# Message passing over a graph: windows of 32 nodes per two tiles, z in two row halves of the array, sums in four column strips, cycles of 20 gathered and 4 picked tiles

## The chip, the cores and the metric

The kernel runs on one core of one Trainium2 chip. Its time is device microseconds of one execution. Engines: PE is TensorE, DVE is VectorE, ACT is ScalarE, POOL is GpSimd, SP is SyncE; all five run their own instruction lists and meet at semaphores.

## The reference

12500 nodes with 48 features, 400000 edges with 32 features each, hidden width 128. The edges come sorted by their destination.

```python
h = jnp.maximum(_layernorm(x, axis=-1), 0.0)
tmp = jnp.concatenate([h[dst], h[src], edge_attr], axis=1)
msg = jax.nn.relu(tmp @ W1 + b1) @ W2 + b2
out = x + jax.ops.segment_sum(msg, dst, num_segments=12500)
```

## The kernel before

The edges are cut into tiles of 128. W1 is split by rows: h[dst] contributes through a table a_table = h @ W1[0:48] + b1, h[src] through b_table = h @ W1[48:96], both held in DRAM, and the edge features through W1[96:128]. A **prologue** computes the layer norm and both tables, and gathers the x rows of 64 early tiles (POOL, L534).

The **main loop** has 95 cycles of 8 steps. A step holds four or three tiles in turn (STEP_TILES), and a window of 48 consecutive nodes covers all destinations of a step. For each step:

- SP (load_edges, load_a) loads the destinations, broadcast over 48 partitions, the edge features, and the 48 rows of a_table that begin at the window's first node (read by a value_load).
- POOL (gather_group, L541 to L548) waits for the step's indices and gathers one row of b_table per edge, one indirect DMA per tile. The indices are copied for POOL by ACT (take_idx, L655), one copy per step, once the sums of eight steps ago are done.
- DVE builds two one-hot matrices of destination against window: make_hot (L996, edges on partitions) and make_hot_t (L1009, nodes on partitions, written above the edge features in lhs; it also sums the degree of each node).
- PE computes z = lhs x rhs, that is a_table's row by the one-hot plus the edge part, with K = 96 (make_z, L1303). DVE adds the gathered rows (add_z, L1018), ACT rectifies (L671).
- PE sums over the edges of each node with the other one-hot (make_sums, L1311). For each pair of steps ACT copies the sums (L675), PE multiplies by W2 and adds degree x b2 (fold, L1318; the scaled b2 comes from ACT, L664), and DVE adds the result into the output in SBUF (add_out, L1031; the two bases are loaded first, L1021).

Beside its 28 gathered tiles, each cycle has one group of four **picked** tiles, whose rows of h are not gathered: PE picks them from a table of h in SBUF, by a one-hot over the key (key_hot on DVE, L1042) in 8 runs of nine matmuls (run_p, L1327; 480 or 400 columns), ACT multiplies the run's parts by a mask (pick, L690, 11 small instructions a tile) and DVE sums them (sum_picked, L1064). Their z, sums and fold follow with the functions that end in _tail. 16 groups of early tiles take the same way in the first cycles, from x rows gathered in the prologue. The output add of a tail (add_out_tail, L1113) has a base loaded right before it.

The order of the work on each engine is written out by hand, in a function cycle per engine: j counts the eight slots of a cycle, each with one of the picked tiles' runs.

Of the kernel before, what the change touches and what calls it, by code (L numbers as in the profile page):

```python
# [5 lines left out]
F32 = mybir.dt.float32  # L6
# [5 lines left out]
ds = bass.ds  # L12
# [4 lines left out]
SLOTS = 4  # L17
ROWS = 8
WIN = 48
EPS = 1e-5  # L20
PAD_NODE = 64
PERIOD = 8
# [13 lines left out]
LEAD = 4  # L36
STEP_TILES = (4, 3)
TWO_STEPS = sum(STEP_TILES)
LEAD_TILES = LEAD // 2 * TWO_STEPS
GATHER_TILES = PERIOD // 2 * TWO_STEPS  # L40
CYCLE_TILES = GATHER_TILES + TILES
CYCLES = 95
EXTRA = 4
EXTRA_TILES = EXTRA // 2 * TWO_STEPS
PAD_TILES = 3
COUNT_PIECES = 16
ALL_TILES = EARLY * TILES + LEAD_TILES + CYCLES * CYCLE_TILES - TILES + EXTRA_TILES


def gnn(nc, x_rows, x_main, x_last, x_t, src_t, src_p, dst_t, dst_n, edge_t, w1, b1, w2, b2, out_t):  # L50
# [5 lines left out]
    cycles = CYCLES  # L56
    groups = EARLY + LEAD + cycles * (PERIOD + 1) - 1 + EXTRA
    true_tiles = n_tiles - PAD_TILES
    n_edges = true_tiles * P
    items = cycles - 1  # L60
    fetched = LEAD + cycles * PERIOD + EXTRA
# [5 lines left out]
    runs = TILES * len(RUN_PARTS)  # L67
# [6 lines left out]
    e_row = 64  # L74
    k_rows = e_row + edge_feat
    h_rows = 2 * feat + 1
    late = 16
    late_groups = late + 2
# [5 lines left out]
    assert hidden == P and 0 < last < P and feat == WIN and k_rows <= P  # L84
    assert chunks * chunk_tiles == node_tiles and chunk_tiles == 2 * units
    assert n_tiles == ALL_TILES and cycles > EARLY + 5
    assert BLOCKS * PARTS >= node_tiles and RUN_PARTS[0] * words <= BANK and runs == PERIOD
    assert PERIOD == 2 * SLOTS == ROWS and LEAD == SLOTS and early_tiles == EARLY_A + EARLY_B + EARLY_C
# [6 lines left out]
    base_row = nc.dram_tensor("base_row", [1, groups], F32).ap()  # L95

    ctx = ExitStack()
    with ctx:
# [10 lines left out]
        gath = sb("gath", [P, SLOTS, TILES, hidden])  # L109
        gath_more = sb("gath_more", [P, 2, TILES, hidden])  # L110
        lhs = sb("lhs", [k_rows, SLOTS, e_cols])
        rhs = sb("rhs", [k_rows, SLOTS, hidden])
        onehot = sb("onehot", [P, SLOTS, TILES, WIN])
        deg = sb("deg", [WIN, SLOTS])
        b2_deg = sb("b2_deg", [e_row + WIN, 2, feat])
        pair_ident = sb("pair_ident", [e_row + WIN, 2 * WIN])
        sums = sb("sums", [P, 2 * WIN])
        sums_p = sb("sums_p", [P, WIN])
        idx = sb("idx", [P, ROWS, TILES], I32)
# [7 lines left out]
        rhs_p = sb("rhs_p", [P, hidden])  # L127
        p_b2_deg = sb("p_b2_deg", [P, feat])
        p_deg = sb("p_deg", [P, 1])
# [13 lines left out]
        iota_gen = sb("iota_gen", [P, gen_cols])  # L143
        iota_part = sb("iota_part", [P, 1])
        base_f = sb("base_f", [1, groups])
        base_i = sb("base_i", [1, groups], I32)
# [12 lines left out]
        gath_late = key_sb[:].rearrange("p a c -> p (a c)")[:, 0:2 * e_cols].rearrange("p (s t h) -> p s t h", s=2, t=TILES)  # L159

        def rows_of(k):
            u = k % ROWS
            return gath[:, u, :, :] if u < SLOTS else (gath_more, gath_late)[(u - SLOTS) // 2][:, u % 2, :, :]
# [4 lines left out]
        dst_bc = nodes[e_row:e_row + WIN, win_at:win_at + SLOTS * e_cols].rearrange("p (s c) -> p s c", s=SLOTS)  # L168
        first_node = nodes[e_row:e_row + WIN, win_at + SLOTS * e_cols:win_at + SLOTS * e_cols + groups]
        bc_at = win_at + SLOTS * e_cols + groups  # L170
        base_bc = nodes[:, bc_at:bc_at + groups]
        early_at = bc_at + groups
        early_a = nodes[:, early_at:early_at + EARLY_A * feat].rearrange("p (t f) -> p t f", f=feat)
        gath_cols = gath[:].rearrange("p s t h -> p (s t h)")
# [37 lines left out]
        p_onehot = part(TILES * WIN).rearrange("p (t w) -> p t w", t=TILES)  # L212
        inside = sq_sb[:].rearrange("p t f -> p (t f)").rearrange("p (b c) -> p b c", b=2)
        gen_z = gath[:, 0, 0, :]
        gen_b = gath[:, 1, 0, :]
        gen_a = gath[:, 2, 0, :]
        gen_zt = gath[:, 3, 0, :]

# [1272 lines left out]
```

## Time and profile before

| | |
|---|---|
| time, median of 3 runs | 4868.43 us (4867.09 to 4872.94) |
| the profiled execution | 4863.53 us, of which the span is 4861.7 us |
| instructions in it | 95063 |
| TensorE's granted clock, mean | 0.844 |
| HBM traffic | 362.58 MB read, 17.04 MB written, 78 GB/s over the span |

The page and the queries follow one profiled execution. A row of the timeline gives start, duration (us), engine, line and operation, out<-in, and in brackets how long the engine had been idle before it and what released it. "remote" means that the releaser could not be found among this core's engines and queues. PE's matmul ends are modelled.

### The profile page before, as it was taken

The page shows a single profiled execution, that of the slowest core. Times are in us where ns is not written, and L with a number is a line of the kernel's source. Part 1 is how long each engine was busy: PE and PEld are TensorE (multiplying, and loading weights), DVE is VectorE, ACT ScalarE, POOL GpSimd, SP SyncE. Part 2 cuts the span into 40 slices and gives each one's busy share as a digit, 9 for nine tenths or more (in the row PEclk, how much of TensorE's full clock was granted, in tenths as well). Part 3 has the DMA queues.
Part 4 walks back from the last instruction along what each step waited for, and adds up shares of the span by engine and source line. Part 5 has one row for each costly group of instructions (what it writes and reads, how often), then busy time and mean ns, then how long its engine had stood idle before and what let it go on. Part 6 is the DMA issues. An engine that isn't in the chain of part 4 may idle for free.

```text
span 4861.7 us, 95063 instructions
## 1 busy us (share of the span) xinstructions
PE 3976.4 (82%) x21992; PEld 3426.1 (70%) x21992; DVE 2555.4 (53%) x5906; ACT 2028.6 (42%) x7414; POOL 2604.2 (54%) x2766
## 2 busy tenths in 40 slices
PE   3588888888888888888888888888888888888887
PEld 3577777777767777776777777777777777777676
DVE  3555555555555555555555555555555555555554
ACT  2344444444444444444444444444444444444443
POOL 5455545555555555555555555555555555555554
PEclk9988887888888888888888888888888888888887
DMA  4522222222222222222222222222222222222223
GB/s 146 133 76 73 73 73 71 78 74 78 73 77 75 76 73 76 73 76 74 77 75 74 75 76 74 74 75 76 77 73 76 73 75 75 76 74 77 72 78 78
DMA packets 286659, 380.48 MB, mean 78 GB/s; under 512 B 90916, under 2 KB 190549, under 8 KB 285542
## 3 DMA queue, kind: packets, MB, share of 16 engines
q1 hardware_dynamic: 198342, 201.58, 14.5%
q0 software_dynamic: 88064, 177.91, 14.5%
q10 hardware_dynamic: 208, 0.49, 0.1%
q8 instruction: 16, 0.26, 0.0%
q14 instruction: 29, 0.24, 0.0%
HBM read 362.58 MB, written 17.04 MB: 78 GB/s over the span
## 4 chain that ended last, share of the span: by engine, by line
another core or an unknown queue 33%; DVE 19%; issue 19%; DVEq 12%; PE 11%; ACT 4%; SPq 1%; DMA 0%; ACTq 0%
DVEq L1021 6%; DVE lhs L1009 6%; PE ps L1327 4%; PE ps L1303 3%; DVE work L1064 2%; PE ps L1311 2%; DVE p_hot L1042 2%; ACT work L690 2%; DVE onehot L996 2%; DVE nodes L1031 2%; DVE gath L1018 1%; DVEq L1110 1%; DVEq L1009 1%; DVE key_sb L1018 1%
## 5 line engine op out<-in xcount | busy, mean ns | idle before, releaser
L1327 PE MATMUL ps<-h_tab,p_hot 128*128 128x480 f32 (+1 forms) x6768 | 1952.6, 431 | 284.8 <-issue 279.1
L546 POOL DMA_INDIRECT gath<-b_table,idx x1344 | 1271.8, 946 | 1153.0 <-ACT idx L655 707.8
L1327 PEld LDWEIGHTS ps<-h_tab,p_hot 128*128 128x128 f32 x6768 | 1450.0, 227 | 501.2 <-issue 377.1
L690 ACT ACTIVATE work<-ps,work 128x80 f32<-128x80 f32 x4136 | 1033.3, 406 | 1744.7 <-remote 1527.4
L1303 PE MATMUL ps<-rhs,lhs 96*128 96x128 f32 x5376 | 927.2, 321 | 280.6 <-issue 156.2
L1303 PEld LDWEIGHTS ps<-rhs,lhs 96*128 96x128 f32 x5376 | 797.8, 223 | 422.2 <-issue 355.6
L1031 DVE TENSOR_TENSOR nodes<-ps,nodes 48x48 f32 x768 | 153.9, 200 | 1640.2 <-remote 1537.8
L546 POOL DMA_INDIRECT gath_more<-b_table,idx x672 | 634.2, 944 | 550.3 <-ACT idx L655 358.2
L546 POOL DMA_INDIRECT key_sb<-b_table,idx x672 | 633.8, 943 | 504.8 <-ACT idx L655 311.4
L1009 DVE TENSOR_SCALAR_CACHE_REDUCE lhs<-nodes 48x512 f32<-48x512 f32 (+1 forms) x768 | 520.2, 677 | 29.0 <-issue 2.2
L1042 DVE TENSOR_TENSOR p_hot<-work,ps 128x1152 fp32r<-128x1152 f32 x376 | 506.6, 1347 | 43.9 <-PE ps L1327 29.7
L1311 PE MATMUL ps<-onehot,gath 128*128 128x48 f32 x2688 | 410.3, 300 | 49.0 <-ACT gath L671 48.8
L1311 PEld LDWEIGHTS ps<-onehot,gath 128*128 128x128 f32 x2688 | 403.4, 227 | 61.4 <-ACT gath L671 61.1
L1064 DVE TENSOR_REDUCE work<-work 128x80 f32<-128x880 f32 x376 | 398.0, 1058 | 0.0
L655 ACT COPY idx<-src_sb 128x4 int32 (+1 forms) x760 | 155.4, 204 | 505.4 <-remote 444.8
L996 DVE TENSOR_TENSOR onehot<-ps,dst_rel 128x192 f32<-128x192 f32 (+1 forms) x768 | 249.9, 325 | 124.5 <-remote 103.3
L671 ACT ACTIVATE gath<-gath 128x512 f32<-128x512 f32 (+1 forms) x384 | 219.7, 572 | 131.9 <-issue 96.8
L664 ACT ACTIVATE b_deg<-b_bc,deg 48x48 f32<-48x48 f32 x768 | 256.6, 334 | 20.0
L1018 DVE TENSOR_TENSOR gath<-ps,gath 128x512 f32<-128x512 f32 (+1 forms) x384 | 239.8, 624 | 37.1 <-issue 28.0
L1317 PEld LDWEIGHTS ps<-sums,w_sb 128*48 128x48 f32 x768 | 68.3, 131 | 244.2 <-issue 136.4
L1311 PE MATMUL ps<-onehot,key_sb 128*128 128x48 f32 x1344 | 210.6, 306 | 26.8 <-ACT key_sb L671 26.7
L1311 PEld LDWEIGHTS ps<-onehot,key_sb 128*128 128x128 f32 x1344 | 209.6, 235 | 29.2 <-ACT key_sb L671 29.0
(138 smaller groups left out, 3005.7 us busy)
## 6 DMA issues: line engine op xcount, KB each, us to landing
nodes<-dst_row SPq DMA_DIRECT2D x494, 96.0 KB
nodes<-dst_row SPq DMA_DIRECT2D x384, 72.0 KB
lhs<-in_edge_t SPq DMA_DIRECT2D x384, 64.0 KB
work<-key_row SPq DMA_DIRECT2D x94, 256.0 KB
gath<-b_table,idx POOLq DMA_INDIRECT x1344
lhs<-in_edge_t SPq DMA_DIRECT2D x384, 48.0 KB
rhs<-a_table SPq DMA_DIRECT2D x768, 24.0 KB
gath_more<-b_table,idx POOLq DMA_INDIRECT x672
```

Of the source, the lines that this page charges most:

```text
L546: pool.indirect_dma_start(rows[:, t, :], None, b_table, bass.IndirectOffsetOnAxis(ap=idx[:, u, t:t + 1], axis=0)).then_inc(gathered[u], 16)
L664: nc.scalar.activation(b2_deg[r:r + WIN, k // 2 % 2, :], b2_bc[0:WIN, :], ACT.Copy, scale=deg[:, u:u + 1]).then_inc(b2_ready, 1)
L690: m = nc.scalar.activation(p_sel[:, t % 2, :, at_j], ps_run[:, q, j * words:(j + 1) * words], ACT.Copy, scale=p_mask[:, at_j, t:t + 1])
L996: nc.vector.tensor_tensor(onehot[:, u, 0:n, :], iota_ps.unsqueeze(1).to_broadcast([P, n, WIN]), dst_rel[:, ds(tile_of(k, it), n)].unsqueez ...
L1009: nc.vector.tensor_scalar(lhs[0:WIN, u, 0:cols], dst_bc[:, u, 0:cols], first_node[:, ds(g, 1)], None, ALU.is_equal, ALU.add, accum_out=deg ...
L1018: nc.vector.tensor_tensor(z, ps_z[:, k % 2, 0:n * P], z, ALU.add).then_inc(z_added, 1)
L1021: bases = [dve.value_load(base_i[0:1, ds(group_of(k - 1 + h, it), 1)], min_val=0, max_val=n_nodes - WIN) for h in range(2)]
L1042: nc.vector.tensor_tensor(p_hot[:, t % 2, :, :], p_key[:, t * P:(t + 1) * P].unsqueeze(1).to_broadcast([P, BLOCKS, P]), key_iota_ps.unsque ...
L1064: nc.vector.tensor_reduce(p_words[:, t, :], p_sel[:, t % 2, :, :], AX.X, ALU.add).then_inc(p_h_ready, 1)
L1303: mm = nc.tensor.matmul(ps_z[:, k % 2, t * P:(t + 1) * P], lhs[:, u, t * P:(t + 1) * P], rhs[:, u, :], start=True, stop=True)
L1311: mm = nc.tensor.matmul(ps_sum[:, k % 2 * WIN:(k % 2 + 1) * WIN], rows_of(k)[:, t, :], onehot[:, u, t, :], start=(t == 0), stop=(t == step ...
L1327: mm = nc.tensor.matmul(ps_run[:, q, 0:m * words].rearrange("p (j w) -> p j w", j=m), p_hot[:, t % 2, i, :], h_tab[:, first:first + BLOCKS ...
```

## The change

The window shrinks from 48 to 32 nodes and covers two tiles instead of a step, so a step of four tiles has two windows ("halves"), each with its own base. A cycle has five steps of four gathered tiles (20 instead of 28) and four picked tiles, at eight run slots; the steps stand at slots 0, 2, 3, 5 and 6. There are 128 cycles instead of 95, so 2560 tiles are gathered (before 2688) and 504 are picked (before 376). The loops are unrolled by two cycles.

z of a step takes four matmuls with K = 64: the two halves lie on partitions 0 to 63 and 64 to 127 of lhs, and write to two banks of PSUM. There is now one z buffer instead of two. Gathered rows are 129 wide with a column of ones, which gives the degree. The sums run over sets: A and B (two steps each), C (the last step of the cycle before, and a picked group) and D (an early group, in early cycles). A set's one-hots, 32 wide, are the stationary side and its rows the moving side, in four strips of 32 columns of the array. The result has nodes on partitions; it is copied by ACT, turned by a transpose on PE (turn_sums), copied again (copy_turned, with the scaling of b2), folded, and added by DVE 32 nodes at a time, with a base loaded ahead of each add. Indices are copied once a cycle for all 20 gathers, and POOL waits once a cycle. In each slot PE does its run first. The edge features and destinations are loaded in two halves, which makes an outermost dimension of 2, and each step reads two bases on SP.

The diff, cut to its core:

```diff
-WIN = 48
+HALF = 2
+STEPS = 5
+BODY = 2
+STEP_AT = (0, 2, 3, 5, 6)
+WIN = 32
-CYCLES = 95
+CYCLES = 128
...
+                sp.dma_start(dst_bc[:, u, :], dst_flat[:, ds(at_m, e_cols)].rearrange("o (h c) -> (o h) c", h=2).unsqueeze(1)
+                             .to_broadcast([2, WIN, half_cols])).then_inc(dst_loaded[u], 16)
+                sp.dma_start(lhs[quad:quad + 2 * edge_feat, u, :], edge_t[:, ds(at_m, e_cols)].rearrange("f (h c) -> h f c", h=2)
+                             ).then_inc(loaded[u], 16)
...
+            def load_a(m, it):
+                u, half = m % SLOTS, group_of(m, 0) * 2
+                for h, row in enumerate((0, P - WIN)):
+                    base = sp.value_load(base_i[0:1, ds(it * (2 * BODY * CYCLE_GROUPS) + half + h, 1)],
+                                         min_val=0, max_val=n_nodes - WIN)
+                    sp.dma_start(rhs[row:row + WIN, u, :], a_table[ds(base, WIN), :]).then_inc(loaded[u], 16)
...
-            def gather_group(k, it):
-                s, u, rows = it * PERIOD + k, k % ROWS, rows_of(k)
-                pool.wait_ge(idx_ready, s + 1)
+            def gather_group(m, it):
+                c, i, rows = m // STEPS, m % STEPS, rows_of(m)
+                for t in range(TILES):
+                    n = i * TILES + t
+                    pool.indirect_dma_start(
+                        rows[:, t, 0:hidden], None, b_table,
+                        bass.IndirectOffsetOnAxis(ap=idx[:, c % BODY, n:n + 1], axis=0)).then_inc(gathered[m % ROWS], 16)
+            def gather_cycle(c, it):
+                pool.wait_ge(idx_ready, cycle_of(c, it) + 1)
...
-            def take_idx(k, it):
-                s, u, n = it * PERIOD + k, k % ROWS, step_tiles(k)
-                act.wait_ge(summed, s - ROWS + 1)
-                nc.scalar.copy(idx[:, u, 0:n], src_sb[:, ds(tile_of(k, it), n)]).then_inc(idx_ready, 1)
+            def take_idx(c, it):
+                act.wait_ge(summed, set_of(c - 1, "C", it) + 1)
+                nc.scalar.copy(idx[:, c % BODY, :], src_sb[:, ds(tile_of(c * STEPS, it), GATHER_TILES)]).then_inc(idx_ready, 1)
...
+            def copy_turned(c, kind, it):
...
+                nc.scalar.activation(b2_deg[0:part, :], b2_bc[0:part, :], ACT.Copy, scale=sums[0:part, hidden:r_cols]
                                      ).then_inc(b2_ready, 1)
+                act.wait_ge(turned, n + 1)
+                nc.scalar.copy(sums_t[:, 0:part], ps_turn[:, 0:part]).then_inc(turn_copied, 1)
...
+                    if j == 1 and c:
+                        copy_turned(c - 1, "B", it)
+                        copy_sums(c, "C", it)
+                        if c + 1 < cycles:
+                            take_idx(c + 1, it)
...
+                for h, row in enumerate((0, P - WIN)):
+                    node = first_node[h * quad:(h + 1) * quad, ds(it * (2 * BODY * CYCLE_GROUPS) + half + h, 1)]
+                    hot = nc.vector.tensor_scalar(lhs[row:row + WIN, u, :], dst_bc[h * quad:(h + 1) * quad, u, :], node, None,
+                                                  ALU.is_equal)
...
+            def add_set(c, kind, it):
+                n = 0
+                for what, m, _ in members(c, kind, 0):
...
+                    for h in range(2):
+                        base = dve.value_load(base_i[0:1, ds(it * (2 * scale) + 2 * group + h, 1)],
+                                              min_val=0, max_val=n_nodes - WIN)
+                        if n == 0:
+                            dve.wait_ge(folded, set_of(c, kind, it) + 1)
+                        if n or c or kind != "A":
+                            dve.wait_ge(out_added, adds_before(c, kind, it) + n)
+                        nc.vector.tensor_tensor(out_sb[:, ds(base, WIN)], ps_out[:, n * WIN:(n + 1) * WIN],
+                                                out_sb[:, ds(base, WIN)], ALU.add).then_inc(out_added, 1)
+                        n += 1
...
+            def make_z(m, it):
+                u = m % SLOTS
+                pe.wait_ge(hott_ready, step_of(m, it) + 1)
+                if m:
+                    pe.wait_ge(z_added, step_of(m - 1, it) + 1)
+                for t in range(HALF):
+                    for h in range(2):
+                        mm = nc.tensor.matmul(ps_z[:, h, t, :], lhs[h * hi:(h + 1) * hi, u, t * P:(t + 1) * P],
+                                              rhs[h * hi:(h + 1) * hi, u, :], start=True, stop=True)
                 mm.then_inc(z_ready, 1)
...
+                pieces = [x for what, m, _ in members(c, kind, 0) for x in halves_of(what, m)]
+                for t in range(HALF):
+                    for q, (hot, r) in enumerate(pieces):
+                        mm = nc.tensor.matmul(ps_sum[q * quad:(q + 1) * quad, :], hot[:, t, :], r[:, t, :],
+                                              start=(t == 0), stop=(t == HALF - 1))
...
+            def turn_sums(c, kind, it):
+                n, part = set_of(c, kind, it), nodes_of(c, kind)
+                pe.wait_ge(sums_copied, n + 1)
+                pe.sem_inc(waited)
+                nc.tensor.transpose(ps_turn[:, 0:part], sums[0:part, 0:hidden], ident[0:part, 0:part]).then_inc(turned, 1)
```

## Rows read from the trace of the kernel before

**Rows 1.** The page, part 1: busy time, share of the span, instructions.
```profile
PE 3976.4 (82%) x21992; PEld 3426.1 (70%) x21992; DVE 2555.4 (53%) x5906; ACT 2028.6 (42%) x7414; POOL 2604.2 (54%) x2766
```

**Rows 2.** The page, part 4: the chain that ended last, by engine.
```profile
another core or an unknown queue 33%; DVE 19%; issue 19%; DVEq 12%; PE 11%; ACT 4%; SPq 1%; DMA 0%; ACTq 0%
```

**Rows 3.** Waits, 2000 to 4000 us: waiter <- releaser: us, times, mean us.
```profile
DVE nodes L1031 <- remote: 793.9, 155, 7.1
ACT work L690 <- remote: 705.1, 142, 7.3
```

**Rows 4.** Timeline of one pair of steps, 3014.9 to 3026 us.
```profile
3014.97 0.94 POOL L546 DMA_INDIRECT gath<-b_table,idx  x1 [4.25 <-ACT idx L655]
...
3016.28 2.22 PE L1327 MATMUL ps<-h_tab,p_hot 128*128 128x480 f32 x9
...
3018.64 0.33 PE L1318 MATMUL ps<-pair_ident,b_deg 112*48 112x96 f32 x2
...
3018.89 1.16 PE L1303 MATMUL ps<-rhs,lhs 96*128 96x128 f32 x8
...
3022.58 0.94 POOL L546 DMA_INDIRECT gath<-b_table,idx  x1 [0.30 <-issue]
...
3025.17 1.06 ACT L690 ACTIVATE work<-ps,work 128x80 f32<-128x80 f32 x4 [5.87 <-remote]
...
3025.25 0.54 DVE L1031 TENSOR_TENSOR nodes<-ps,nodes 48x48 f32 x2 [3.57 <-remote]
```

**Rows 5.** Windows: stretch, us, PE, PEld, DVE, ACT, POOL busy, PEclk, DMA share, GB/s.
```profile
20.00:90.00 70.00, 10.78 (x45) 9.28 (x43) 7.72 (x18) 6.42 (x15) 50.47 (x53) 1.00 0.27 57
95.00:145.00 50.00, 46.77 (x219) 45.45 (x220) 42.20 (x79) 37.06 (x95) 0.00 (x0) 1.00 0.76 223
```

**Rows 6.** Timeline, 155 to 196 us: the first gathers of the loop.
```profile
155.71 0.94 POOL L546 DMA_INDIRECT gath<-b_table,idx  x1 [69.40 <-DMA b_table<-nodes]
...
170.63 1.94 PE L1311 MATMUL ps<-onehot,gath 128*128 128x48 f32 x8 [0.17 <-ACT gath L671]
...
177.21 0.56 DVE L1018 TENSOR_TENSOR gath<-ps,gath 128x384 f32<-128x384 f32 x1 [5.05 <-remote]
...
190.21 0.94 POOL L546 DMA_INDIRECT key_sb<-b_table,idx  x1 [0.30 <-issue]
...
194.71 0.19 ACT L655 COPY idx<-src_sb 128x4 int32<-128x4 int32 x1 [24.14 <-remote]
```

**Rows 7.** Line L1031, 2000 to 4000 us: count, ns min/median/max, first and last start.
```profile
L1031 DVE TENSOR_TENSOR nodes<-ps,nodes x330: 199/200/203, 2009.6 to 3995.3; 48x48 f32 x165
```

**Rows 8.** Instructions by line and form: count, busy us, mean ns, idle before.
```profile
L690 ACT ACTIVATE work<-ps,work 128x80 f32<-128x80 f32 x4136 | 1033.3, 406 | 1744.7 <-remote 1527.4 <-PE ps L1327 122.7 <-issue 94.0
L1042 DVE TENSOR_TENSOR p_hot<-work,ps 128x1152 fp32r<-128x1152 f32 x376 | 506.6, 1347 | 43.9 <-PE ps L1327 29.7 <-issue 6.5 <-remote 4.7
...
L1064 DVE TENSOR_REDUCE work<-work 128x80 f32<-128x880 f32 x376 | 398.0, 1058 | 0.0
L1009 DVE TENSOR_SCALAR_CACHE_REDUCE lhs<-nodes 48x512 f32<-48x512 f32 x384 | 285.8, 744 | 16.3 <-issue 2.2
...
L1018 DVE TENSOR_TENSOR gath<-ps,gath 128x512 f32<-128x512 f32 x192 | 132.8, 692 | 3.1
...
L996 DVE TENSOR_TENSOR onehot<-ps,dst_rel 128x144 f32<-128x144 f32 x384 | 115.7, 301 | 18.9 <-remote 12.3 <-PE ps L1311 4.8 <-issue 1.5
...
L932 DVE TENSOR_SCALAR sq_sb<-dst_rel 128x196 f32<-128x196 f32 x8 | 2.0, 245 | 0.0
```

**Rows 9.** Timeline of DVE, 3014.07 us: an add behind another.
```profile
3014.07 0.20 DVE L1113 TENSOR_TENSOR nodes<-ps,nodes 48x48 f32 x1 [0.76 <-DVE nodes L1031]
```

**Rows 10.** Windows of the loop, columns as above: the granted clock.
```profile
3003.00:3007.00 4.00, 4.00 (x17) 3.72 (x17) 3.81 (x8) 2.60 (x11) 3.05 (x4) 0.50 0.39 115
3016.00:3020.00 4.00, 4.00 (x28) 3.32 (x26) 3.84 (x12) 1.79 (x7) 2.96 (x3) 1.00 0.33 86
```

**Rows 11.** The page, part 3: a DMA queue, packets, MB, share of 16 engines' span.
```profile
q1 hardware_dynamic: 198342, 201.58, 14.5%
```

More of the change, by code:

```diff
@@ new lines, in cycle @@
+            def cycle(c, it):
+                for i in range(STEPS):
+                    m = (c + 1) * STEPS + i
+                    if m < fetched:
+                        load_edges(m, it)
+                        load_a(m, it)
+                    if i == 0 and has_early(c):
+                        load_tail(c - 1, BODY, it, place_e(c - 1, it), c == 1)
+                    if i == (3 if has_early(c) else 0) and has_tail(c):
+                        load_tail(p_group(c - 1, 0), BODY * CYCLE_GROUPS, it, place_p(c - 1, it))
+                    if i == STEPS - 1 and has_runs(c + 1):
@@ L569, in _ @@
+            gather_cycle(0, 0)
+            gather_cycle(1, 0)
+            with pool.Fori(0, (cycles - BODY) // BODY) as it:
+                gather_cycle(2, it)
+                gather_cycle(3, it)
             pool.wait_ge(flag_ready, 1)
@@ L747, in cycle @@
                         keep_early(c, it)
-                    if j == 6 and not first:
+                    if j == 6 and has_tail(c):
                         rectify_tail(place_p(c - 1, it))
+                    if j == 7:
+                        if has_early(c):
+                            copy_turned(c, "D", it)
+                        copy_sums(c, "B", it)
             keep_words(3)
@@ L1122, in cycle @@
+            def cycle(c, it):
+                for j in range(RUNS):
+                    i = in_steps(j)
+                    m = None if i is None else c * STEPS + i
+                    if m is not None:
+                        add_z(m, it)
+                    if j == 0 and has_tail(c):
                         sum_picked(2, c - 1, it)
-                    if j == 1 and not final:
+                    if j == 1 and has_runs(c):
                         key_hot(1, c, it)
-                    if j == 2 and not first:
+                    if j == 2 and has_tail(c):
@@ L1413, in _ @@
                 cycle(2, it)
+                cycle(3, it)
             cycle(EARLY, 0)
             cycle(EARLY + 1, 0)
-            with pe.Fori(0, cycles - 3 - EARLY) as it:
+            with pe.Fori(0, (cycles - 6 - EARLY) // BODY) as it:
                 cycle(EARLY + 2, it)
-            cycle(cycles - 1, 0, final=True)
-            for k in range(fetched, fetched + 3):
-                if k == fetched:
-                    make_z(k - 1, 0)
-                make_sums(k - 3, 0)
-                if k % 2 == 0:
-                    fold(k - 3, 0)
-                if k == fetched:
-                    fold_tail(place_p(items - 1, 0))
+                cycle(EARLY + 3, it)
@@ L1428, in _ @@
+            for c in range(cycles - 4, cycles):
+                cycle(c, 0)
+            make_sums(cycles, "C", 0)
+            turn_sums(cycles - 1, "B", 0)
+            fold(cycles - 1, "B", 0)
+            turn_sums(cycles, "C", 0)
+            fold(cycles, "C", 0)
             pe.wait_ge(flag_ready, 1)
```

918 lines of the change are left out of this document (424 added, 494 removed).

## The prediction

> **What bounds the kernel now.** I read the page from its top, then went into one stretch of the steady loop. By busy shares no engine is full: PE 82%, DVE 53%, ACT 42%, POOL 54% [rows 1]. The chain that ended last says why: its largest entry, 33%, is "another core or an unknown queue" [rows 2]. There is only one core, so the releaser is one that the profile cannot name. The waits, grouped by who is released, show two names between 2000 and 4000 us: DVE's output adds (155 times 7.1 us on average) and ACT's picks (142 times 7.3 us), both "remote" [rows 3]. Both wait for TensorE, so the next view is the timeline of one pair of steps [rows 4]. POOL starts seven gathers at 3014.97; the last is issued at 3022.58 and ends at 3023.52. PE's run of nine matmuls ends at 3018.50 (3016.28 + 2.22) and its fold at 3018.97. The consumers of these two, ACT's pick and DVE's add, start only at 3025.17 and 3025.25, together, 1.65 us after the last issue ended. So what PE had finished reached the others more than 6 us late, and then at once.
>
> I read this as: while POOL's gathers are in flight, PE's signals to ACT and DVE are mostly held, and the end of the burst lets them go. The prologue holds a longer burst to test that on. 28 gathers run from 155.71 to 191.15 (190.21 + 0.94); PE's sums of 170.63 end at 172.57, and ACT's index copy that needs them starts at 194.71, 22.1 us later and 3.56 us after the burst [rows 6]. It is not airtight: DVE's add at 177.21 in the same rows got a PE signal in the middle of that burst. How much leaks I take from two stretches of the prologue [rows 5]: between 20 and 90 us, mostly under a burst of 64 gathers, PE did 45 matmul records in 70 us (0.64 per us); between 95 and 145, with no gather, 219 in 50 us (4.38 per us). The ratio is 0.15. Some of the first stretch may have lacked work, so 0.15 is rough.
>
> Hence the loop's pace now: 330 adds are 165 pairs of steps between 2009.6 and 3995.3 [rows 7], 1985.7/164 = 12.1 us a pair. That is 8.6 us of burst (3014.97 to 3023.52), 1.65 of hold, and nearly 2 us in which ACT finishes its picks, copies indices and restarts POOL. A cycle of four pairs moves 32 tiles in 48.4 us, and 384 pairs are 4646 of the 4863.5 us of the profiled execution, against whose time the sum is made (it lies 0.1% under the median of 4868.4). The rest, 217 us, is prologue (to 194.71) [rows 6] and end (22 us).
>
> **The change, part by part.** *Gathers.* 2560 instead of 2688, 128 fewer. At today's spacing, (3022.58 - 3014.97)/6 = 1.27 us [rows 4], POOL saves 162 us. But they now come as one burst of 20 a cycle, since gather_cycle waits once for one index copy: 19 x 1.27 + 0.94 = 25.1 us. Hold behind it: 1.65 us [rows 4], or 3.56 [rows 6]; I take 1.65, as the loop's bursts are the nearer case, and keep 3.56 for the range.
>
> *What can run under a burst.* take_idx(c+1) stands in ACT's slot 1, behind copy_sums(C), so burst c+1 starts in slot 1 of cycle c. What PE signalled before the hold serves slots 1 and 2, perhaps 3. After that each slot needs a PE signal: run_p waits for the picks of two runs ago, make_z now waits for the add of the step before (one z buffer, no longer two), turn_sums, fold and add_set follow each other. So the rest of the cycle, slots 3 to 7 and 0, 1 of the next, to the next index copy, mostly follows the release. I price it by DVE's list in order, since DVE takes part in each slot [rows 8]:
> add_z 4 x 0.69 = 2.8; key_hot 3 x 1.35 = 4.0; sum_picked 2 x 1.06 = 2.1; make_hot 4 x 0.30 = 1.2 (128 elements, by the 144-element form); make_hot_t 4 x 2 = 8 halves of 32 x 256 at 0.25 (a plain compare of 196 columns, L932) to 0.37 (half of L1009's 0.744), 0.26 taken as the accumulate is gone, 2.1; the tail's hots by the same forms, 0.8.
> Three add_sets of four adds: an add is 0.20, but each has its own value_load behind the add before it. Where one stands so today (L1113), 0.76 us lie between [rows 9]; two adds under loads done ahead take 0.54 [rows 4]. I take 0.95 for three adds of a set and 0.2 for the first: 3 x 3.05 = 9.1; low end 12 x 0.2 = 2.4.
> Sum 22.1 us, low 15.4. Between them PE and ACT own what DVE waits for: z and sums 1 us each (L1303's eight took 1.16 [rows 4]), four small ACT copies at 0.25 (L690: 1033.3/4136 [rows 8]): 3.1 us. Chain 25.2, low 18.5. Leak under the burst: 0.15 x 23.3 us (26.75 less the first 3.5, in which signals pass) = 3.4 us done early. Left: **21.8 us**, low 15.1; without leak 25.2.
>
> *TensorE.* 128 more picked tiles are 128 x 2 runs, at most 2.22 us each, 568 us of PE in the whole kernel. z in two row halves takes at most what it does today (1.16 for eight) and at best half; sums, transposes and folds about 4 us in the stretch. After the release PE owes five runs (11.1), five z's (4), the tail (1.1) and that 4: 20 us beside DVE's 25, hidden at full clock. Granted clock was 0.50 in one 4 us window and 1.00 in another, with 17 and 28 matmuls done, a factor of 1.65 [rows 10]: at 1.2 GHz all through, 33 us, not hidden (a rival).
> *ACT.* 768 scalings of b2 go, 382 come; the new picked tiles add 128 x 11 x 0.25 = 352 us in the whole kernel; each cycle has 44 picks as before, paced by the runs. Index copies fall from 768 to 128: that shortening is real, but what it shortens (a 0.2 us copy per step [rows 6]) is small beside the hold.
> *SP.* Four DMAs and two value_loads a step (three and one before). Loads are issued a cycle ahead (load_edges behind z_ready of five steps back, load_a behind it), with over 20 us to land: nothing; without that cover a step's loads would add their landing to make_hot_t.
> One thing could move this. Queue q1 moved 198342 packets in 14.5% of 16 engines' span, 57 ns each [rows 11]; no row shows on which engines. The Trainium skill ("DMA: Bandwidth & Descriptors", Rules for kernel authors) says that an access pattern whose outermost dimension is below 16 confines the DMA to at most that many engines. The new dst and edge loads have 2 outermost. By that rule 64 packets a step queue on either engine, an estimate of 3.6 us; if the last gather landed behind one such step each cycle, the sum would rise by 126 x 3.6 = 457 us. The sum goes without it.
>
> **Sum.** Cycle: 25.1 + 1.65 + 21.8 = **48.5 us** for 24 tiles, where 48.4 us carried 32. Start: both first bursts (40 gathers) run from 155.71 to about 207.8 (39 x 1.27 + 0.94 + 1.65); cycle 0 and two slots at free pace 35; then 126 cycles x 48.5 = 6111; the last chain 22; the early items' sets, 16 x about 3 us (two adds and a transpose), 48; the end as now, 22. Together **6445 us**. Own range: cycle 25.1 + 1.65 + 15.1 = 41.8 gives 5602; 25.1 + 3.56 + 25.2 = 53.9 gives 7126.
>
> **The rivals.** *Signals pass between the gathers, faster.* If a burst of 20 in the loop does not hold PE's signals (or passes over 0.69 of them), the engines' own work sets the pace. DVE's whole cycle is then the bound: 5 add_z 3.5, 4 key_hot 5.4, 4 sum_picked 4.2, hots 5, 12 adds in three sets 9.1, small ones 2: 29, with waits about 33 us; 335 + 126 x 33 = 4493. It decides at a cycle of (4863.5 - 335)/126 = 35.9 us, that is 9.1 us of chain left after the release. For it speaks the add at 177.21; against it the 22 us of the long burst [rows 6] and the 155 adds that wait 7.1 us [rows 3].
> *Partial passage.* At a share of 0.3 to 0.6 in place of 0.15, the chain left is 25.2 - 23.3 x share, 18.2 to 11.2 us, and the time 6000 to 5120; near 5560. For it speaks that 0.15 comes from a stretch that may have lacked work.
> *Half clock.* PE rests in the burst and its list after the release runs at the lower level: 33 - 3.4 = 29.6 us, cycle 56.3, 7429. For it speaks that PE's clock does fall in the loop [rows 10]; against it, that it was 1.00 in both prologue stretches, in one of which PE did little [rows 5].
> *The change does little*, since burst shape does not matter and tiles per cycle cancel: within 0.2%, hardly.
>
> **How the numbers follow.** Main forecast 0.64; faster 0.16; partial passage 0.11; half clock 0.07; no change 0.02. Without the faster rival and the unchanged case 0.82 is left: the range runs from partial passage's 5100 to half clock's 7450, and takes in the main case's own 5602 to 7126. A difference under about 0.2% could not be told from none here. Faster 0.16, same 0.02, slower 0.82.
>
> **What would show it.** Right: in the timeline of after, POOL issues 20 gathers in about 25 us, then stands idle for about 20; in the second half of a burst DVE and ACT show "remote" idle of 10 us or more that ends within 2 us of the last landing; POOL busy near 40%; DVE busy in the 20 us after it, with add gaps of 0.7 to 0.8 us. Wrong: PE-fed pieces on ACT and DVE run evenly under the burst, no idle over 3 us, cycle at 33; or POOL's idle is ended by something other than the index copy; or PE shows a granted clock near 0.5 behind each burst.

## The result and the profile after

The changed kernel takes 7450.6 us (median of 10) against 4867.8 us of the kernel before: ratio 1.530, interval 1.528 to 1.533. The forecast had the direction, but its value, 6445 us, was 13% short, and the median lies at the very end of its range (7450), 0.6 us beyond it. One of the ten executions took 8956.9 us; the other nine lie between 7430.95 and 7467.10 us, with a median of 7447.95. The profiled execution took 7438.2 us, its span 7436.0.

Part 1 of the page after (busy time, share, instructions), which answers to [rows 1], and part 4, the chain that ended last, to [rows 2]:

```profile
PE 4401.2 (59%) x24448; PEld 3186.8 (43%) x24448; DVE 2823.4 (38%) x6642; ACT 2117.7 (28%) x7946; POOL 2490.0 (33%) x2636
...
another core or an unknown queue 36%; issue 17%; PE 13%; SPq 12%; DVE 8%; DVEq 8%; DMA 6%; ACT 1%; ACTq 0%
```

Every engine's share fell: the span grew by 2574 us, PE's busy time by 425 and DVE's by 268, so most of the growth is waiting. The largest entry of the chain is still the releaser that the profile cannot name, and two entries are new: SP's queue (12%, before 1%) and DMA (6%, before 0%).

The length of a cycle comes from the index copies, one a cycle (line L670, 2000 to 4000 us: count, ns, first and last start):

```profile
L670 ACT COPY idx<-src_sb x36: 210/211/213, 2019.5 to 3982.1; 128x20 int32 x36
```

1962.6/35 = 56.1 us for 24 tiles; the forecast said 48.5. One such cycle in the timeline of the changed kernel, from one burst of gathers to the next (the columns of [rows 4]):

```profile
3027.85 0.94 POOL L559 DMA_INDIRECT gath<-b_table,idx  x1 [30.45 <-ACT idx L670]
...
3030.48 0.38 PE L1348 MATMUL ps<-ident,b_deg 128*48 128x128 f32 x2
...
3035.10 0.34 PE L1305 MATMUL ps<-rhs,lhs 64*128 64x128 f32 x1 [1.17 <-issue]
...
3036.55 0.37 PE L1305 MATMUL ps<-rhs,lhs 64*128 64x128 f32 x1 [1.11 <-issue]
...
3037.95 0.37 PE L1373 MATMUL ps<-ident,p_h 128*48 128x128 f32 x1 [1.04 <-issue]
...
3051.61 0.94 POOL L559 DMA_INDIRECT early_c<-b_table,idx  x1 [0.30 <-issue]
...
3056.43 0.33 ACT L691 ACTIVATE b_deg<-b_bc,sums 128x48 f32<-128x48 f32 x1 [23.80 <-remote]
3056.51 0.18 DVE L1047 TENSOR_TENSOR nodes<-ps,nodes 48x32 f32 x1 [23.49 <-remote]
...
3060.38 3.30 PE L1359 MATMUL ps<-h_tab,p_hot 128*128 128x400 f32 x9
...
3072.35 1.35 DVE L1058 TENSOR_TENSOR p_hot<-work,ps 128x1152 fp32r<-128x1152 f32 x1 [3.34 <-DMA work<-key_row]
...
3073.76 3.74 PE L1359 MATMUL ps<-h_tab,p_hot 128*128 128x480 f32 x9 [2.77 <-DVE p_hot L1058]
...
3081.29 0.21 ACT L670 COPY idx<-src_sb 128x20 int32 x1
...
3082.28 0.98 POOL L559 DMA_INDIRECT gath<-b_table,idx  x1 [29.74 <-ACT idx L670]
```

Twenty gathers take from 3027.85 to 3052.55, 24.7 us. PE's fold ends at 3030.86, and the add that needs it starts at 3056.51, 25.7 us later: ACT and DVE stand still for more than 23 us. PE itself is slowed as well: behind 3033 its matmuls come mostly one by one, 1.4 us apart or more. The release comes 3.9 us after the last issue ended (1.65 us in [rows 4], 3.56 in [rows 6]). From there to the index copy it is 24.9 us, the copy takes 0.2, and POOL starts 0.8 us after it. The same cycle in windows (columns as in [rows 5, 10]):

```profile
3027.80:3033.00 5.20, 5.20 (x48) 3.91 (x47) 5.02 (x13) 2.98 (x12) 3.93 (x5) 1.00 0.19 53
3033.00:3056.40 23.40, 7.41 (x20) 3.60 (x17) 0.01 (x1) 0.00 (x0) 14.97 (x16) 0.57 0.20 52
3056.40:3063.60 7.20, 4.68 (x14) 3.64 (x14) 4.81 (x11) 4.11 (x17) 0.00 (x0) 0.51 0.07 23
3063.60:3073.60 10.00, 7.39 (x63) 5.88 (x62) 5.09 (x13) 4.22 (x17) 0.00 (x0) 1.00 0.22 54
3073.60:3078.00 4.40, 4.24 (x17) 3.33 (x17) 2.62 (x9) 1.18 (x5) 0.00 (x0) 0.61 0.19 47
3078.00:3082.00 4.00, 3.64 (x35) 2.90 (x32) 3.92 (x7) 3.25 (x15) 0.00 (x0) 1.00 0.10 28
```

The second row is the loss: in 23.4 us DVE and ACT do nothing, and PE has 20 matmul records, against 48 in the 5.2 us before. The granted clock drops to 0.57 in that stretch, stays at 0.51 in the 7.2 us behind the release, and dips again (0.61) behind PE's wait for a key.

The waits of 2000 to 6000 us (us, times, longest), which answer to [rows 3]:

```profile
POOL gath L559 <- ACT idx L670: 2249.6, 72, 33.9
ACT b_deg L691 <- remote: 1664.8, 71, 24.1
DVE nodes L1047 <- remote: 1650.2, 71, 23.8
...
DVE nodes L1047 <- DVE nodes L1047: 357.4, 561, 0.7
...
DVE p_hot L1058 <- DMA work<-key_row: 250.6, 72, 4.2
```

Each cycle has one remote wait of 23 us on ACT and on DVE. Two smaller ones follow behind the release: some eight gaps of 0.64 us between output adds (357.4/561), 5.0 us a cycle, and 3.5 us for the key load. The key's is the only load in the whole list.

### The profile page after: what moved, and what is told of

Same layout as the page of the kernel before. It is cut to its first block, busy times and chain, and to the rows that moved or that the text cites. A ratio compares the mean times of both kernels' runs of the same rounds, so it can differ in the third digit from the quotient of the medians.

```text
span 7436.0 us, 109657 instructions
## 1 busy us (share of the span) xinstructions
PE 4401.2 (59%) x24448; PEld 3186.8 (43%) x24448; DVE 2823.4 (38%) x6642; ACT 2117.7 (28%) x7946; POOL 2490.0 (33%) x2636
## 3 DMA queue, kind: packets, MB, share of 16 engines
q0 software_dynamic: 83968, 169.51, 8.8%
## 4 chain that ended last, share of the span: by engine, by line
another core or an unknown queue 36%; issue 17%; PE 13%; SPq 12%; DVE 8%; DVEq 8%; DMA 6%; ACT 1%; ACTq 0%
PE ps L1359 7%; DVEq L1041 6%; DMA work<-key_row 5%; SPq L432 4%; PE ps L1305 3%; SPq L434 3%; DVE lhs L1025 2%; SPq L392 2%; SPq L390 2%; DVE work L1079 1%; DVE nodes L1047 1%; PE ps L1347 1%; DVE gath L1033 1%; DVE onehot L1012 1%
## 5 line engine op out<-in xcount | busy, mean ns | idle before, releaser
L1359 PE MATMUL ps<-h_tab,p_hot 128*128 128x480 f32 (+1 forms) x9072 | 2785.9, 450 | 988.8 <-issue 661.7
L1359 PEld LDWEIGHTS ps<-h_tab,p_hot 128*128 128x128 f32 x9072 | 2048.1, 237 | 1574.1 <-issue 1067.7
L1047 DVE TENSOR_TENSOR nodes<-ps,nodes 48x32 f32 x1564 | 285.7, 183 | 3490.2 <-remote 2769.4
L705 ACT ACTIVATE work<-ps,work 128x80 f32<-128x80 f32 x5544 | 1386.9, 414 | 161.9 <-DVE work L1072 110.3
L1305 PE MATMUL ps<-rhs,lhs 64*128 64x128 f32 x5120 | 639.2, 329 | 1040.1 <-issue 642.2
L1305 PEld LDWEIGHTS ps<-rhs,lhs 64*128 64x128 f32 x5120 | 459.0, 215 | 1252.3 <-issue 1000.9
L675 ACT ACTIVATE gath<-gath 128x512 f32<-128x512 f32 x384 | 242.5, 632 | 1643.5 <-DVE gath L1033 1536.8
L559 POOL DMA_INDIRECT early_c<-b_table,idx x512 | 483.0, 943 | 176.2 <-issue 155.7
L1025 DVE TENSOR_SCALAR lhs<-nodes 32x256 f32<-32x256 f32 x1280 | 459.4, 359 | 29.9
L1033 DVE TENSOR_TENSOR gath<-ps,gath 128x512 f32<-128x512 f32 x384 | 264.6, 689 | 288.8 <-issue 172.1
```

The costliest lines, as they stand in the source:

```text
L559: pool.indirect_dma_start(rows[:, t, 0:hidden], None, b_table, bass.IndirectOffsetOnAxis(ap=idx[:, c % BODY, n:n + 1], axis=0)).then_inc(g ...
L675: nc.scalar.activation(z, z, ACT.Relu).then_inc(r_ready, 1)
L705: m = nc.scalar.activation(p_sel[:, t % 2, :, at_j], ps_run[:, q, j * words:(j + 1) * words], ACT.Copy, scale=p_mask[:, c % 2, at_j, t:t + 1])
L1025: hot = nc.vector.tensor_scalar(lhs[row:row + WIN, u, :], dst_bc[h * quad:(h + 1) * quad, u, :], node, None, ALU.is_equal)
L1033: nc.vector.tensor_tensor(z, ps_z, z, ALU.add).then_inc(z_added, 1)
L1047: nc.vector.tensor_tensor(out_sb[:, ds(base, WIN)], ps_out[:, n * WIN:(n + 1) * WIN], out_sb[:, ds(base, WIN)], ALU.add).then_inc(out_adde ...
```

## The experiments

The theory is that of the prediction: while POOL's gathers are in flight, TensorE's signals to ACT and DVE are held, so the length of a burst decides, and what is left of the cycle follows the release one step after another. The rival is that the changed work is long by itself. The kernel before took 4889.8 us beside the first four runs, 4798.3 beside the next four, 4783.0 beside the last four. Each of these numbers, and each of the runs, is a single execution. Cycles are compared beside times, but a cycle may carry the same difference of up to 2.2%; where that matters, it is also given scaled to 4867.8 us by the kernel before beside it. They are taken from the index copies between 2000 and 4000 us, as above.

### The burst cut into groups (e1, e2)

e1: a group of four waits for the step of the same place a cycle before.

```diff
                 for i in range(STEPS):
+                    if c > 1:
+                        pool.wait_ge(r_ready, step_of((c - 1) * STEPS + i, it) + 1)
+                        pool.sem_inc(waited)
                     gather_group(c * STEPS + i, it)
```

> The changed kernel, with POOL's 20 gathers of a cycle cut into five groups of four: each group after the first two cycles waits until ACT has rectified the step of the same place a cycle before. Theory (a long burst holds TensorE's signals until it has landed): a group of four takes 4.7 us and its hold some 2 to 4 us, so the cycle falls from 56 us to 42 to 50, time 5600 to 6650 us. Rival (the new chain of work is long by itself, the shape of the burst does not matter): the cycle stays at 56, time within 2% of 7440 us.

Measured: 6719.6 us, cycle 50.4 us; better than the changed kernel by a tenth, 1% above the range expected. The timeline of POOL in e1 says why not more:

```profile
3018.33 0.95 POOL L559 DMA_INDIRECT gath<-b_table,idx  x1 [15.35 <-ACT key_sb L678]
...
3022.09 0.94 POOL L559 DMA_INDIRECT gath<-b_table,idx  x1 [0.30 <-ACT key_sb L678]
...
3032.11 0.94 POOL L559 DMA_INDIRECT gath<-b_table,idx  x1 [0.30 <-issue]
3042.76 0.94 POOL L559 DMA_INDIRECT gath<-b_table,idx  x1 [9.71 <-ACT early_c L678]
```

The groups did not stay apart (between 2000 and 4000 us: 40 bursts of 12, 30 of eight). What they wait for is itself held, and is given by the time POOL gets to the next group, as from 3018.33 to 3033.05.

e2: eight groups of two or three, each but the first behind one more pick of the cycle before. (The last two cycles are taken out of the loop for it, not shown.)

```diff
+                    if c > 1 and n and n * RUNS // GATHER_TILES > (n - 1) * RUNS // GATHER_TILES:
+                        pool.wait_ge(p_picked, min(run_of(c - 1, n * RUNS // GATHER_TILES + 1, 0), items * RUNS) + it * (BODY * RUNS))
+                        pool.sem_inc(waited)
                     pool.indirect_dma_start(
```

> The changed kernel, with the 20 gathers cut into eight groups of two or three, each behind one of the eight picks of the cycle before. In the trace of the changed kernel the last ACT or DVE piece starts 4.75 us after a burst's first issue; a group of three ends its issues at 3.4 us. Theory (hold): hardly any signal is held, cycle 35 to 42 us, time 4750 to 5650 us. Rival (long chain): 56 us, within 2% of 7440.

Measured: 5702.2 us, cycle 41.8 us, just above the range. A third of the groups stayed apart (122 of some 380 between 2000 and 4000 us); the others merged into bursts of five to eight. Both runs leave the work as it is and only spread the same gathers; they take 10% and 23% off the time. That the shape of the burst does not matter is out.

### No gathers (e3, e12)

e3 is the changed kernel, e12 the kernel before, each with the gathers of the loop left out, so that stale rows are added (the first two cycles' gathers stay, in e12 those of the first 12 steps).

The edit of e3 (that of e12 takes out the same two things under the older names):

```diff
-            with pool.Fori(0, (cycles - BODY) // BODY) as it:
-                gather_cycle(2, it)
-                gather_cycle(3, it)
...
+                if m < 2 * STEPS:
+                    dve.wait_ge(gathered[m % ROWS], 16 * TILES)
```

> Leaves the gathers out after the first two cycles (40 and the early ones stay), so that stale rows are added; all else is as in the changed kernel. It measures the cycle that the engines alone need. Theory (hold): 30 to 37 us, time 4100 to 5000 us, and no remote waits over 3 us on ACT and DVE. Rival (long chain): 45 us or more, time over 6000 us.

> The kernel before without its gathers after the first 12 steps, so that stale rows are added. It measures what the engines of the kernel before need alone, beside 4421.6 us of the changed kernel without gathers. Theory (gathers hold signals in the kernel before too, some 5 of 12.1 us a pair): 3400 to 4200 us. Rival (its engines set the pace anyway): over 4600 us.

Measured: e3 4421.6 us, e12 3317.5 us, which is a little below the 3400 expected. Part 1 of the page of e3 and its index copies:

```profile
PE 3481.9 (79%) x24448; PEld 2756.4 (62%) x24448; DVE 2792.0 (63%) x6642; ACT 2096.7 (47%) x7946; POOL 105.0 (2%) x116
...
L667 ACT COPY idx<-src_sb x64: 210/211/213, 2017.2 to 3977.1; 128x20 int32 x64
```

Part 1 of the page of e12 and its index copies of 2000 to 3000 us, one a step:

```profile
PE 3181.6 (96%) x21992; PEld 2916.8 (88%) x21992; DVE 2531.8 (76%) x5906; ACT 2085.9 (63%) x7414; POOL 104.7 (3%) x120
...
L650 ACT COPY idx<-src_sb x250: 187/194/206, 2000.8 to 2997.9; 128x3 int32 x125
```

Without gathers the changed cycle is 1959.9/63 = 31.1 us for 24 tiles; the kernel before needs 8 x 997.1/249 = 32.0 us for 32 tiles, with PE busy 96% of the time. Neither shows a remote wait on ACT or DVE in those stretches. This splits the loss in two. Of the 2583 us between the two kernels (7450.6 - 4867.8), 1104 remain without gathers (4421.6 - 3317.5; 1025 when each is scaled by the kernel before beside it). That part goes with the changed work; more picked tiles and more handshakes in a row are the likely reasons, but no run takes them apart. The other 1500 or so go with the gathers: 25.0 of 56.1 us of the changed cycle, 16.4 of 48.4 us of the old one.

### Longer bursts in the kernel before (e8)

```diff
                 for k in range(LEAD, LEAD + PERIOD):
+                    if k % 4 == 0:
+                        pool.wait_ge(idx_ready, it * PERIOD + k + 4)
+                        pool.sem_inc(waited)
                     gather_group(k, it)
```

> The kernel before, with one edit: in the loop POOL waits for the indices of four steps before it gathers for them, so that bursts of seven become bursts of 14; nothing else is changed. Theory (hold): a burst takes 17.5 us, its hold some 3 us, and what three of four slots need follows it, 8 to 12 us, so four steps take 29 to 33 us instead of 24.2: time 5700 to 6450 us. Rival (the shape of the bursts does not matter): within 2% of 4870 us.

Measured: 6364.5 us, 33% over the kernel before beside it, with one wait added ahead of every fourth step and no work changed. The timeline of e8, ends of two waits behind a burst and the next burst:

```profile
3027.16 0.94 POOL L546 DMA_INDIRECT gath<-b_table,idx  x1 [0.30 <-issue]
3030.70 1.35 DVE L1045 TENSOR_TENSOR p_hot<-work,ps 128x1152 fp32r<-128x1152 f32 x1 [9.94 <-remote]
3030.81 1.27 ACT L693 ACTIVATE work<-ps,work 128x80 f32<-128x80 f32 x5 [10.89 <-remote]
...
3044.30 0.94 POOL L546 DMA_INDIRECT gath_more<-b_table,idx  x1 [16.21 <-ACT idx L658]
```

The signature is that of the changed kernel: a wait ended by nothing named, 2.6 us after the last issue, and POOL idle for 16.2 us until the index copies that the others' steps allow. This is the clearest evidence that the length of the burst does it. The hold is not complete, though: of e8's 177 remote waits over 3 us on ACT and DVE (2000 to 4000 us), 95 end inside a burst, most often (40) behind its seventh gather. In the kernel before it is 42 of 290, in the changed kernel none of 70.

### What stands behind the release (e4, e5, e6)

e4 loads the bases of a set ahead of its adds:

```diff
-                        base = dve.value_load(base_i[0:1, ds(it * (2 * scale) + 2 * group + h, 1)],
-                                              min_val=0, max_val=n_nodes - WIN)
-                        if n == 0:
-                            dve.wait_ge(folded, set_of(c, kind, it) + 1)
...
+                        bases.append(dve.value_load(base_i[0:1, ds(it * (2 * scale) + 2 * group + h, 1)],
+                                                    min_val=0, max_val=n_nodes - WIN))
+                dve.wait_ge(folded, set_of(c, kind, it) + 1)
+                for n, base in enumerate(bases):
```

> The changed kernel, with the two or four bases of a set of output adds loaded before the first add instead of one ahead of each. In its trace 0.66 us lie between two adds of a set, nine such gaps a cycle, 5.9 us. If they lie on the path behind the release (as the prediction has it): cycle 50 us, time 6700 us. Rival (they are beside other waits, such as that for the key load, 3.5 us): under 2 us a cycle, time over 7200 us.

e5 moves SP's key load ahead of the loads of the cycle's last step:

```diff
                     m = (c + 1) * STEPS + i
+                    if i == STEPS - 1 and has_runs(c + 1):
+                        load_key(c + 1, it)
                     if m < fetched:
                         load_edges(m, it)
...
-                    if i == STEPS - 1 and has_runs(c + 1):
-                        load_key(c + 1, it)
```

> The changed kernel, with SP's key load for the next cycle put ahead of the loads of the cycle's last step instead of behind them. In the changed kernel's trace key_hot waits for that load 72 times for 250.6 us, 3.5 us a cycle, behind the release. If this wait lies on the path: 3 to 3.5 us a cycle, time near 7020 us. Rival (the adds with their loads of bases end as late): under 1 us a cycle, time over 7310 us.

e6 is both:

> Both edits together: bases of a set loaded ahead of its adds (alone 7354.7 us, 85 us less than the changed kernel) and the key load early. Theory (two obstacles side by side behind the release, each hiding the other): 5 to 8 us a cycle, 6430 to 6810 us, far more than the two alone. Rival (neither is on the path): the sum of the two alone, a few per cent at most.

Measured: e4 7354.7 us, cycle 55.1; e5 7081.3 us, cycle 53.0; e6 6740.2 us, cycle 49.4. The key load alone is worth 3.1 us a cycle, near what was expected; the bases alone 1.0, so that here the rival of e4 held; and both together 6.6, more than the 4.1 of the two. Scaled, the three are 2.3, 1.2 and 5.9 us: the key load falls short of its 3 to 3.5, the order stays, and both together are still worth more than the two. Time that e4 saves between adds goes in part into a longer wait for the key, as the waits of e4 (2000 to 4000 us) show:

```profile
DVE p_hot L1057 <- DMA work<-key_row: 160.2, 37, 5.3
```

160.2/37 is 4.3 us each time, 3.5 in the changed kernel. In the timeline of e6 the four adds of a set take 1.14 us in place of 2.80 (3056.51 to 3059.31):

```profile
3044.60 1.14 DVE L1047 TENSOR_TENSOR nodes<-ps,nodes 48x32 f32 x4 [23.61 <-remote]
```

The remote wait of 23.6 us stays, as it must under an unchanged burst.

### What of a gather it is (e7, e11)

e7 gathers rows of 16 numbers instead of 128, e11 rows for 32 of the 128 partitions, each after the first two cycles, with the other data left stale.

```diff
+            b_narrow = b_table.rearrange("n (k c) -> (n k) c", c=16)
...
-                        rows[:, t, 0:hidden], None, b_table,
+                        rows[:, t, 0:hidden if c < 2 else 16], None, b_table if c < 2 else b_narrow,
```

> The changed kernel, but after the first two cycles each of the 20 gathers fetches rows of 16 numbers instead of 128 (from the same table, read as rows of 16), so that the other columns are stale; number, order and indices of the gathers stay. Theory A (what holds TensorE's signals is data of gathers still on the way): the rows land before the next issue, the hold is gone or short, cycle 35 to 42 us, time 4750 to 5650 us. Theory B (POOL's issuing itself holds them): no change, over 7100 us.

```diff
-                        rows[:, t, 0:hidden], None, b_table,
-                        bass.IndirectOffsetOnAxis(ap=idx[:, c % BODY, n:n + 1], axis=0)
+                        rows[0:P if c < 2 else 32, t, 0:hidden], None, b_table,
+                        bass.IndirectOffsetOnAxis(ap=idx[0:P if c < 2 else 32, c % BODY, n:n + 1], axis=0)
```

> The changed kernel, but after the first two cycles each gather fetches rows for 32 of the 128 partitions (the others stay stale): as many gathers, a quarter of the rows in each. Theory A (the hold goes by how many rows POOL writes out): issues or hold shorter, cycle under 48 us, time under 6400. Theory B (by the number of gathers, whatever their size): over 7100 us.

Measured: e7 7302.3 us, cycle 54.7 us; e11 7409.5 us, cycle 55.8. The queue of the gathers (part 3 of the page: packets, MB, share) moved 169.51 MB in the changed kernel. In e7:

```profile
q0 software_dynamic: 83968, 25.01, 3.7%
```

and in e11, from the view of the DMA queues:

```profile
q0 software_dynamic: 83968, 45.65, 2.6%
```

With a seventh or a quarter of the bytes the cycle stays within 3%. So the hold comes neither from the amount of data on the way nor from the rows of a gather. In the changed kernel itself the gathers' last packet ends at 3053.74, 2.7 us before the release of 3056.43. The packets stay at 83968 in all three, so their number is not ruled out. An issue on POOL takes 0.86 us in e11 (0.94 before), and the next one follows after 1.17 us (1.25 before). The first issue of a burst of e11, its second and last, and the release:

```profile
3029.29 0.86 POOL L559 DMA_INDIRECT gath<-b_table,idx  x1 [34.75 <-ACT idx L670]
3030.45 0.87 POOL L559 DMA_INDIRECT gath<-b_table,idx  x1 [0.30 <-issue]
...
3051.46 0.86 POOL L559 DMA_INDIRECT early_c<-b_table,idx  x1 [0.30 <-issue]
...
3058.02 0.18 DVE L1047 TENSOR_TENSOR nodes<-ps,nodes 48x32 f32 x1 [23.69 <-remote]
```

What is left is the number of gathers, or the time that POOL is busy issuing them. The two can be told apart by when the release comes. Counted from a burst's first issue, the first remote wait of ACT or DVE to end behind the burst ends after 28.5 us in the changed kernel, 28.4 in e7 and 28.3 in e11 (medians, 2000 to 4000 us). e11's burst ends 1.7 us sooner, and its hold behind the last issue is longer by nearly as much (5.2 us for 3.8). Shorter bursts fit the same count: 10.3 us behind seven gathers (the kernel before), 17.5 behind 12 (e1), 19.8 behind 14 (e8). All are 1.41 to 1.47 us a gather, where POOL issues one every 1.25 (1.17 in e11). So the release follows the number of gathers (or of their packets) and not POOL's time.

### Towards a better version (e9, e10)

e9 joins the edits of e2, e4 and e5.

> Three edits together on the changed kernel: gathers in eight groups of two or three behind the picks (alone 5702 us), bases of a set loaded ahead of its adds, key load early (these two together took 6.5 us off the cycle under the long burst). Theory (hold and serial work add up): the two edits bring 2.5 to 6 us a cycle here too, time 4950 to 5400 us, so near the kernel before but not under it. Rival (the groups' waits set the pace): over 5550 us.

Measured: 5411.6 us, cycle 38.8 us; just above the range. The two edits bring 3.0 us a cycle on top of e2 (41.8), or 2.1 with both cycles scaled, less than half of what they bring under the long burst (6.6 or 5.9). It is the fastest full version of the change that was run, and still 13% slower than the kernel before beside it (4783.0).

e10 joins e4 and e5 and puts a pause behind each group of four that waits for no other engine (cut; the edits of e4 and e5 are as above):

```diff
                     gather_group(c * STEPS + i, it)
+                    if c > 1 and i < STEPS - 1:
+                        for _ in range(3):
+                            pool.value_load(base_i[0:1, 0:1], min_val=0, max_val=n_nodes - WIN)
+                        pool.sem_inc(waited)
```

> The changed kernel with bases ahead and key early, and POOL's gathers in groups of four that wait for no other engine: after each group POOL reads a register value three times, a pause of 1.5 to 2.5 us. In the runs so far TensorE's first signal came 1.0 to 1.4 us after a group of four. Theory (hold ends when POOL's queue has run empty): signals pass in each pause, cycle 36 to 44 us, time 4850 to 5900 us. Rival (the pause is too short, or the hold is by time and not by the queue): over 6500 us, near the 6740 of the two edits alone.

Measured: 6516.7 us, cycle 47.3 us, just inside the rival's range (over 6500). The edit did not do what it was made for. In the timeline of e10 the gap between the fourth gather of a burst and the fifth is 0.30 us as before, so the reads in front of it cost POOL no time that shows:

```profile
3019.13 0.94 POOL L559 DMA_INDIRECT gath<-b_table,idx  x1 [4.31 <-issue]
...
3048.20 0.94 POOL L559 DMA_INDIRECT gath<-b_table,idx  x1 [0.30 <-issue]
3049.45 0.98 POOL L559 DMA_INDIRECT key_sb<-b_table,idx  x1 [0.30 <-issue]
```

Only ahead of the last group of four is there a real pause (4.31 us in the first line), in most cycles: between 2000 and 4000 us there are 35 bursts of 16 and 41 of four. Whether gathers spread evenly in time would let the signals pass is therefore open.

## Why the prediction was right in its direction and short in its size

**Right: the mechanism.** One burst of 20 holds the rest of the cycle, POOL then idles (30 us, not the 20 that were named) and the add gaps are 0.64 us. POOL is busy 33%, not near 40%, as the span came out longer. e8 shows the cause by itself (long bursts made in the kernel before); e1 and e2 (spread) and e3 (taken away) agree. The burst was priced at 25.1 us and took 24.7. The faster rival's bound, 33 us for a cycle without hold, came out at 31.1 (e3); that signals pass freely during a burst of 20 did not.

**Wrong: "Hold behind it: 1.65 us ... I take 1.65".** It is 3.9 us in the cycle shown, near the other bound (3.56, from the burst of 28). The hold grows with the burst: 1.65 us behind seven gathers [rows 4], 2.6 behind 14 (e8), 3.9 behind 20. "The loop's bursts are the nearer case" chose by place where length should have chosen. About 2 us a cycle. Rows 4 and 6 held the count that would have sized it: 10.20 us from first issue to release for seven gathers, 39.0 for 28, so 1.39 to 1.46 us a gather and some 28 to 29 us for 20, where 28.6 were measured in the cycle shown.

**Wrong: "Leak under the burst ... 3.4 us done early".** Between 3033.0 and 3056.4 DVE was busy 0.01 us and ACT not at all. The 45 matmul records of [rows 5] were read as signals that got through. What the trace after shows under a burst is PE's own stream creeping on, 20 records in 23.4 us, while nothing that ACT or DVE wait for next reaches them. 3.4 us a cycle.

**Short: the chain behind the release,** 25.2 us without leak, came out at 25.9 (24.9 to the index copy, 0.2 for it, 0.8 to POOL) in the cycle shown, and 27.5 as a mean (56.1 - 24.7 - 3.9). Its size is near, its terms are not. The adds, the largest term (9.1 us), had gaps of 5.0 us a cycle, and taking these out alone was worth only 1.0 us (e4). The key load, for which the forecast had nothing (it costed the loads of the steps at zero, "issued a cycle ahead", and left out that the key load stands behind them on SP's list), was worth 3.1 (e5); both 6.6 (e6); scaled 1.2, 2.3 and 5.9. Two chains, DVE's adds and SP's loads, run side by side and meet at key_hot; the prediction followed one of them.

**Half true: "hidden at full clock".** Behind the release the clock is at the lower level in one stretch of the cycle and for most of another (0.51 and 0.61 in the windows above), not all through. A granted clock near 0.5 behind each burst was among the signs of being wrong that the prediction named, and it did show. The runs there take 3.30 us (3060.38, 400 columns) and 3.7 us; at full clock, 1.9 and 2.2. That is some 3 us a cycle on PE; whether they lie on the path was not tried. The half-clock rival's 7429 us is close to the measured time by accident: its mechanism, 33 us of PE behind the release, is not what the windows show.

In the sum: 2.2 (hold) + 3.4 (leak) + 2.3 (chain) - 0.4 (burst) = 7.5 us a cycle, where 56.1 - 48.5 is 7.6; 126 x 7.6 = 958 of the 993 us by which 6445 missed the profiled 7438.

What the Trainium skill ("DMA: Bandwidth & Descriptors", Rules for kernel authors) says of an outermost dimension below 16, that it confines a DMA to at most that many engines, was left out of the sum, and no run here shows what it costs: no load was tried in another shape. The waits of the trace after give it no place at the steps, as between 2000 and 6000 us no wait of PE, ACT or DVE in its list is ended by a step's loads or by the landing of a gather; whether it delays the key load, which does end waits, is open. (126 x 3.6 is 454, not the 457 of the prediction; the sum does not hold it.)

## What to carry to other kernels

Look for waits whose releaser is "remote" in a program on one core, and see where their ends fall: in the changed kernel none of the 70 over 3 us (2000 to 4000 us) ends inside a burst of gathers, in the kernel before 42 of 290. Where they fall behind the last of a burst, ask for the length of a burst and not only for the mean rate of gathers. Before steps are batched to save handshakes (20 gathers behind one index copy for 768 small copies), ask what cannot move while the batch runs. And price a chain behind a release by all queues that meet in it: the one that was taken for covered, SP's, was the one that paid when moved.

## What was not expected of the hardware

- Under POOL's indirect gathers TensorE itself creeps, though nothing in the trace makes it wait: some 46 matmul records pass behind the start of a burst of 20, then they come 1.4, 2.1 or 2.8 us apart. PE's signals come out in the same slow way: by the semaphore records of the cycle shown, that of the transpose of 3029.97 came at 3054.18, and the next four between 3056.30 and 3056.55. As PE's matmul ends are modelled, the trace does not tell whether the matmuls or only their signals are late.
- The hold behind the last issue grows with the number of gathers (1.65, 2.6, 3.9 us behind 7, 14, 20) and not with their bytes: with 25.01 MB in place of 169.51 MB its median went from 3.8 to 3.7 us, and the cycle from 56.1 to 54.7. Counted from the first issue, the release comes after 1.41 to 1.47 us a gather: behind seven in the kernel before, 12 in e1, 14 in e8, and 20 in the changed kernel, e7 and e11.
- The granted clock falls while TensorE creeps: it is 1.00 from 3033 to 3036 us and 0.50 from 3039 on, with single matmuls at most 2.8 us apart, and is still at the lower level, 0.51, in the 7.2 us behind the release. So a held engine pays again once it may run: a run of nine matmuls of 400 columns takes 3.30 us there, and 1.89 at 3069.10, where the clock is 1.00.
- Which part of the chip holds the signals stays open. The Trainium skill ("NOTIFIC — the notification-queue block", Interfaces) says that a filled FIFO of the block that takes an engine's records can stall that engine; no run here shows whether that plays a part.
